# Values laid out by head in SBUF and DRAM, and another order of SyncE's transfers at the change of head groups

**Trace summary.** The page is one execution under the profiler, slowest core; times in us unless marked ns, Lnnn a source line. Parts: engine busy times, 40 slices in busy tenths (PEclk is TensorE's granted clock), DMA queues, the critical chain, the costliest instruction groups (busy, mean ns, idle before and its releaser), DMA issues. The chain is left out here.

```text
span 2370.4 us, 51682 instructions
## 1 busy us (share of the span) xinstructions
PE 2304.9 (97%) x20336; PEld 1801.7 (76%) x20336; DVE 1817.4 (77%) x3636; ACT 1912.1 (81%) x2735; POOL 1075.3 (45%) x735
## 2 busy tenths in 40 slices
PE   7889999999999999999799999999999999989997
PEld 4568888888888888888588888888888888766665
DVE  2378888888888888888588888888888888635454
ACT  3269999999999999999699999999999999922221
POOL 5255555555555555542755555555555553000000
PEclk9989999999999999999899999999999999999999
DMA  8932222222333222248433222222322221301110
GB/s 247 309 91 84 84 86 86 85 86 86 86 85 86 86 86 85 86 110 172 118 90 86 81 84 83 86 86 85 86 83 84 81 86 50 92 21 54 54 35 18
DMA packets 177945, 217.21 MB, mean 92 GB/s; under 512 B 34896, under 2 KB 103760, under 8 KB 177200
## 3 DMA queue, kind: packets, MB, share of 16 engines
q1 hardware_dynamic: 175808, 207.82, 30.8%
q0 software_dynamic: 1904, 6.16, 0.9%
HBM read 182.46 MB, written 23.07 MB: 87 GB/s over the span
## 5 line engine op out<-in xcount | busy, mean ns | idle before, releaser
L747 DVE CUSTOM_DVE_ANT_0 exps<-score_ps,mask 128x1024 f32<-128x1024 f32 x1024 | 1227.5, 1218 | 63.6 <-POOLq L148 18.7
L140 POOL TENSOR_SCALAR mask<-adj_part 128x512 bf16<-128x512 int32 x512 | 980.1, 1924 | 278.4 <-DMA adj_part<-in_adj 261.2
L719 ACT ACTIVATE exps<-exps,neg_max 128x2048 f32<-128x2048 f32 x512 | 1021.7, 1999 | 23.6 <-DVE neg_max L758 23.6
L636 PE MATMUL turn_ps<-ident,exps 128*128 128x128 f32 x8192 | 1001.4, 275 | 4.3 <-ACT exps L719 2.5
L636 PEld LDWEIGHTS turn_ps<-ident,exps 128*128 128x128 f32 x8192 | 921.7, 142 | 82.3 <-ACT exps L719 4.1
L706 ACT ACTIVATE turned_sb<-turn_ps 128x512 f32<-128x512 f32 x1536 | 822.1, 598 | 131.2 <-PE turn_ps L636 131.2
L612 PE MATMUL score_ps<-k_stack,q_stack 128*128 128x512 f32 x2048 | 642.2, 425 | 26.4 <-DVE part_max L747 17.1
L656 PE MATMUL ctx_ps<-turned_sb,v_sb 128*32 128x256 f32 x8192 | 468.6, 381 | 0.0
L612 PEld LDWEIGHTS score_ps<-k_stack,q_stack 128*128 128x128 f32 x2048 | 338.9, 191 | 117.8 <-issue 61.1
L656 PEld LDWEIGHTS ctx_ps<-turned_sb,v_sb 128*32 128x32 f32 x8192 | 253.0, 110 | 200.6 <-issue 46.3
L768 DVE COPY turned_sb<-turn_ps 128x512 f32<-128x512 f32 x512 | 353.2, 690 | 39.3 <-PE turn_ps L636 11.2
(11 more groups left out here) (77 smaller groups left out, 695.5 us busy)
## 6 DMA issues: line engine op xcount, KB each, us to landing
adj_part<-in_adj SPq DMA_DIRECT2D x496, 256.0 KB, 2.8
q_stack<-q_halves SPq DMA_DIRECT2D x256, 64.0 KB, 2.4
q_halves<-halves SPq DMA_DIRECT2D x16, 512.0 KB, 6.9
k_stack<-direct SPq DMA_DIRECT2D x64, 128.0 KB, 4.6
k_stack<-k_halves SPq DMA_DIRECT2D x16, 512.0 KB, 9.4
adj_part<-in_adj POOLq DMA_DIRECT2D x16, 256.0 KB, 5.6
x_rows<-in_x SPq DMA_DIRECT2D x8, 512.0 KB, 7.1
k_halves<-halves SPq DMA_DIRECT2D x8, 512.0 KB, 5.8
```

The costliest lines, as they stand in the source:

```text
L140: nc.gpsimd.tensor_scalar(mask[buf][:, c * CONV:(c + 1) * CONV], adj_part[c % 2][:, :], 0.0, MASKED, ALU.is_equal, ALU.mult).then_inc(adj_ ...
L636: last = nc.tensor.transpose(turn_ps[n % TURN_BANKS][:, j * P:(j + 1) * P], part[:, kt * P:(kt + 1) * P], ident[:, :])
L719: nc.scalar.activation(exps[s][:, cols], exps[s][:, cols], ACT.Exp, bias=neg_max[:, b, s:s + 1], scale=1.0, accum_out=half_sums[:, b, half ...
L747: nc.vector.tensor_tensor_reduce(out=exps[s][:, part_of(u, k)], in0=score_ps[s][:, :], in1=mask[u // GROUP % 2 * PAIRED + s][:, k * WIDE:( ...
```

**Starting point.**

| what | value |
|---|---|
| time, median of 3 (lowest to highest) | 2375.76 us (2371.97 to 2379.56) |
| the profiled execution's own time; its span | 2372.11 us; 2370.4 us |
| busy: TensorE, VectorE, ScalarE, GpSimd | 97%, 77%, 81%, 45% of the span |
| TensorE's matmuls of weights times values (L656), first and last start | 149.4 and 2077.9 us |
| granted TensorE clock at 1100-1140, 1140-1160, 1160-1180, 1180-1200 us | 1.00, 0.69, 0.89, 1.00 |
| TensorE's waits between 1100 and 1300 us | one, for VectorE's `part_max` |
| `v_sb<-v_late`, 4 loads of 512 KB: issue to landing | 5.1 / 13.7 / 14.5 us (min / median / max) |
| `adj_part<-in_adj`, 256 KB: issue to landing | 2.8 us (median) |
| `x_in_sb<-in_x`, 512 KB in pieces of 1 KB: issue to landing | 5.7 us (median) |
| the addition that writes `v_sb` (L435), 16 times | 424 ns (median) |

**Reference program.**

```python
mask = adj.astype(jnp.float32) + jnp.eye(n, dtype=jnp.float32)
q = (h @ Wq.T + bq).reshape(n, N_HEADS, D_K)      # k, v alike
scores = jnp.einsum('nhd,mhd->hnm', q, k) / jnp.sqrt(jnp.float32(D_K))
scores = jnp.where(mask[None, :, :] == 0, jnp.float32(-1000000000.0), scores)
attn = jax.nn.softmax(scores, axis=-1)
ctx = jnp.einsum('hnm,mhd->nhd', attn, v).reshape(n, D_MODEL)
attn_out = ctx @ Wo.T + bo
h1 = _layer_norm(h + attn_out, ln1_g, ln1_b)
ff = jax.nn.relu(h1 @ W1.T + b1) @ W2.T + b2
h2 = _layer_norm(h1 + ff, ln2_g, ln2_b)
```

**Patch.** The values of both groups are laid out by head: in SBUF `[P, head, tile, 32]` in place of `[P, tile, 128]`, in DRAM `[head, P, tile, 32]`. One head's 4 KB per partition is one piece on either side, where it was 32 pieces of 128 bytes. The additions that write the values, the store to `v_late` and TensorE's reads follow the new layout. In SyncE's order, `load_v(0)` moves from before `store_pair(14)` to after it, and `load_v(2)` moves from the end of pair 16 to the place of `load_v(3)`, between the two tiles of pair 17.

```diff
-    v_late = nc.dram_tensor("v_late", (N, P), fp32, kind="Internal").ap()
+    v_late = nc.dram_tensor("v_late", (GROUP, P, TILES, DK), fp32, kind="Internal").ap()
...
-        v_sb = sb("v_sb", [P, TILES, P])
+        v_sb = sb("v_sb", [P, GROUP, TILES, DK])
...
-                return eng.dma_start(v_late[b * BANK:(b + 1) * BANK, :].rearrange("(s p) d -> p s d", p=P),
-                                     v_staged[:, b * SUB:(b + 1) * SUB, :])
+                return eng.dma_start(v_late[:, :, b * SUB:(b + 1) * SUB, :].rearrange("h p t d -> p h t d"),
+                                     v_staged[:, :, b * SUB:(b + 1) * SUB, :])
...
-                                    to[:, ds((2 * i + par) * SUB + 2 * k, 2), :],
-                                    v_ps[k][:, :].rearrange("p (s n) -> p s n", s=2)[:, :, g * P:(g + 1) * P],
-                                    bias_v[:, :, g * P:(g + 1) * P], ALU.add)
+                                    to[:, :, ds((2 * i + par) * SUB + 2 * k, 2), :].rearrange("p h s d -> p s h d"),
+                                    v_ps[k][:, :].rearrange("p (s g h d) -> p s g h d", s=2, g=GROUPS, h=GROUP)[:, :, g],
+                                    bias_v[:, :, g * P:(g + 1) * P].rearrange("p s (h d) -> p s h d", h=GROUP), ALU.add)
...
-                    sp.dma_start(v_sb[:, :, h * DK:(h + 1) * DK],
-                                 v_late[:, h * DK:(h + 1) * DK].rearrange("(t p) d -> p t d", p=P)
-                                 ).then_inc(v_in[h], 16)
+                    sp.dma_start(v_sb[:, h, :, :], v_late[h]).then_inc(v_in[h], 16)
...
                     if pair == TURN + 1:
+                        load_v(2)
                         load_v(3)
                     load_tile(PAIRED * pair + 1)
                     if pair == TURN:
                         load_k(1)
-                        load_v(0)
                     store_pair(pair - 2)
                     if pair == TURN:
+                        load_v(0)
                         load_k(2)
                         load_v(1)
                         load_k(3)
-                        load_v(2)
...
-                                v_sb[:, c * SUB + j, head * DK:(head + 1) * DK],
+                                v_sb[:, head, c * SUB + j, :],
```

More of the change, by code:

```diff
@@ L165, in build_gnn_layer @@
             halves = [[sb(f"halves{i}_{o}", [P, 2, BANK], fp32r) for o in range(1, 4)] for i in range(2)]
-            v_staged = sb("v_staged", [P, TILES, P])
+            v_staged = sb("v_staged", [P, GROUP, TILES, DK])
             direct = sb("direct", [P, 2, 2 * BANK], fp32r)
```

**Effect.** The edit hardly moved the run time (-0.21%).

The kernel after takes 2371.08 us (median of 10, 2368.98 to 2373.36) against 2374.56 us before (median of 10). The two medians lie 3.5 us apart; the ratio over all runs is 0.9979, 95% interval 0.9971 to 0.9987: a gain of 5.0 us, between 3.1 and 6.9, where 17 had been forecast and 2353 to 2368 us given as the range.

A forecast was written before the change was run, and what follows sets the result against it. TensorE was taken to bound attention, with one stall at pair 17. Removing its 15.8 us plus about 2 us of lower clock, 17.8, less a little, gave 17 us: 2359 us, range 2353 to 2368.

The forecast's parts named there:

- Where the kernel is bound: Attention: TensorE 97% busy, waiting once, 15.80 us at the start of pair 17, behind the second mask finished at 1159.4.
- What the stall is worth: Start of pair 17: 15.8 us of TensorE's wait plus about 2 us for lower clock, less a little, 17 us.
- the values' small pieces hold SyncE: SyncE's queue: 4096 pieces of 128 bytes make next transfers take 12.63 to 12.77 us to issue; with 4 KB under 3.
- SyncE is held by the units alone: Before pair 17: unit 63 scored at 1084, keys and q 4 us, second mask at 1134 to 1137, wanted at 1140.8.
- 1088 was forecast: Diagonal block of tile 34 on SyncE's queue: leaves at 1088 us, not 1113, after unit 63's scores at 1084.
- The counter-case: SyncE's queue held by bytes: two loads hold tile 35 back 25 us, mask about 1166, kernel about 2383 us; slower 0.03.

**Why the prediction was wrong.**

The main cause of the measured outcome: the change took away SyncE's held issues and not the bytes that stood behind them. At the change of groups 12 loads of 512 KB of keys (heads 1 to 3, 6.3 MB) lie in SyncE's queue ahead of the `adj` blocks of tile 34, the first of the two tiles (34 and 35) whose masks pair 17 waits for. The DMA engines were busy with what lay there (share 0.99) all the way from the issue of the keys of head 1 to the moment when GpSimd began on tile 34: 45.8 us before, 38.6 us after. In the trace of the kernel after, the packets of 16 KB, nearly all of them keys, add up to 29.2 of these 38.6 us on all 16 engines. So the diagonal block of tile 34 was issued 26.0 us earlier (1087.25 against 1113.26 us) and then took 26.6 us to land in place of 2.0, and GpSimd began on it at 1113.89 against 1115.33 us.

Two runs show that it was the keys. With half of the keys left out GpSimd began at 1092.24 us, TensorE's wait at pair 17 was zero, and the kernel took 2360.07 us. With all keys loaded, but those of two heads issued between the pieces of tile 34, it took 2363.41 us. The gain comes from the values' loads: in pieces of 4 KB they keep the DMA engines busy for less time. With the new layout and the old order the kernel gained as much as with both (ratio 0.9979), and the engines moved that stretch's bytes at 221 GB/s where it had been 191.

Point by point:

- Where the kernel is bound: right. The second mask of pair 17 came late, and TensorE lost 15.8 us to it.
- What the stall is worth: right. The forecast was 15.8 us and some 2 us for the lower granted clock around it. With the stall gone (half of the keys) attention was 1928.5 - 1911.1 = 17.4 us shorter, and the granted clock 1.00 from 1140 to 1180 us, where it had been 0.69 and 0.89.
- That the values' small pieces hold SyncE: right as far as the issue goes. After three of the four loads of 4096 pieces the next transfers took 12 to 13 us to issue; with pieces of 4 KB they took 0.9 to 2.3 us. That this hold was the price of the stall was wrong: with the new layout and the old order no issue was held for long behind a load of values, and TensorE still waited 9.5 us.
- The step that failed: "SyncE is held by the units alone". SyncE's time to issue keys and q, 4 us, was counted as all that they cost, and the diagonal block of tile 34, issued at 1088 us, was given the pace of a tile with no queue in front of it: some 2 us from issue to landing, 23 us from issue to the finished mask. But the 4 us are not the time in which these transfers are moved. From issue to landing the block took 26.6 us, and from its issue to the finished mask lay 46.8 us (1087.25 to 1134.09). The sign was in the profile of before: its page lists four loads of keys per head at 512 KB each and 9.4 us to landing, and the DMA's busy share rises to 0.8 in the slice where the groups change.
- That the block was issued at 1087.25 us, where 1088 was forecast, is luck. The forecast took 1038.80 us, when SyncE issued the keys of head 0, as the moment when unit 60 had its scores. But SyncE came to these keys straight from the `adj` pieces in front of them (1031.81 + 6.95 = 1038.76), and in the trace of the kernel before TensorE's last scores of units 60 and 63 ended at 1032.1 and 1077.2 us, not at 1038.8 and 1084 (lines of TensorE and SyncE, in order of time):

```profile
1030.91 1.18 PE L612 MATMUL score_ps<-k_stack,q_stack 128*128 128x512 f32 x4
...
1031.81 6.95 SPq L541 DMA_DIRECT2D adj_part<-in_adj  x4
...
1075.97 1.18 PE L612 MATMUL score_ps<-k_stack,q_stack 128*128 128x512 f32 x4
```

In the trace of the kernel after, attention began 6.2 us later, and the two differences nearly cancel.

- What the parts gave: the layout alone 0.9979 (0.9969 to 0.9989), the order alone 1.0001 (0.9991 to 1.001). With the order of before, three loads of values stand in front of tile 34, and the layout makes that stretch 45.8 - 41.4 = 4.4 us shorter, about 1.5 us a load. So the layout did help, through the time that the DMA engines need for the small pieces. The order takes a load of values from in front of tile 34 (another 41.4 - 38.6 = 2.8 us) and puts it between tiles 34 and 35; alone, it brought the second mask only 0.5 us nearer.
- The counter-case, that bytes and not pieces hold the queue and that the kernel gets slower (2383 us), had half of the mechanism: the queue was filled by bytes, but mostly by those of the keys, which the change left as they were. The two loads of values in a row did not hold tile 35 back by 25 us: GpSimd waited 3.14 us for its diagonal block.

The Trainium skill, page "Perfetto Trace Analysis", section on the HWDGE DMA instruction, says that the profiled span of such an instruction does not contain the movement of the data, so that it can look fast and still be waiting. The trace agrees: 0.43 us of issue, 26.6 us to landing. The Trainium skill, page "DMA: Bandwidth & Descriptors", section on queues, rings and completion order, says that SyncE has one row of rings and that each DMA engine takes its descriptors in ring order. The two runs on the keys agree: counted from the issue of the keys of head 1, GpSimd had the block of tile 34 after 24.3 us with half of the keys and after 16.1 us with the keys of two heads, one load of values and its q behind it, against 38.6.

One thing stays open. In the traces attention became 6.6 us shorter, in the timed runs the kernel 5.0 us (3.1 to 6.9) faster. The profiled run of the kernel after also began attention 6.2 us later (155.6 against 149.4 us). Of this, 5.3 us were there at the first addition of values (28.5 against 23.2 us), the first instruction that the change touches, so they arose ahead of it: TensorE's first weights landed later (its first matmul at 9.43 against 7.68 us), and its first 16 products for q and k took 10.15 against 7.37 us. But all four traces with the new layout begin attention at 153.2 to 155.6 us, and both with the old one at 149.4 and 151.5. Whether the layout costs something in the first stage is not shown either way. The additions themselves take 424 ns in either layout.

**What to carry to other kernels.**

A held issue was a symptom here: before such a hold is priced, ask what the queue still has to move. Sum the bytes in front of the transfer that is waited for and divide by the rate that the windows show. From the kernel before alone that gives an estimate close to what was measured: the change leaves 14 loads of 512 KB (12 of keys, 2 of values) in front of tile 34, 7.3 MB, which at the 193 GB/s between 1080 and 1100 us take 38 us; it was 38.6. If that fills the wait, as it did here, faster issuing mostly turns issue time into time to landing. Large loads that are not due for long can go between or behind the small ones that a chain waits for; here that took TensorE's wait from 8.2 to 1.3 us with all bytes still moved.

**What the runs showed of the hardware that was not expected.**

A load of 512 KB in 4096 pieces of 128 bytes held the next issues on SyncE's queue for 12.1 to 13.4 us when it was issued among the keys. The fourth such load of the kernel before was issued behind tile 34, in a stretch with a DMA share of 0.56, and there the next issues took 4.74 us.

What it cost the DMA engines was much less than the hold, but not little. In the trace of the kernel before the pieces took 15.6 ns each on average, 4096 x 15.6 / 16 = 4.0 us of all 16 engines for one load; in the kernel after, 128 pieces of 4 KB took 198 ns each, 1.6 us a load. The length of the stretch to tile 34 agrees roughly: with the same order of transfers it differed by 4.4 us for three such loads and by 42.5 - 38.6 = 3.9 us for two, so 1.5 to 1.9 us each, from one trace of each kernel.
